# A fifth slot for the adjacency blocks, and the first block loaded in two halves

## The edit

The sixteen blocks get their places from a table. A fifth slot lies in `at_hi[:, 14:16, :]`, the place of the last two blocks' high halves; it holds blocks 4 and 9. Block 4 is therefore requested without a wait, and blocks 5 to 13 when the block five before them (for 12 and 13: 7 and 8) is done; blocks 14 and 15 wait for 10 and 11, as before. The transposed `x` of blocks 14 and 15, which lay there, goes to `zT` instead, in a copy of its own. Block 0 comes as two transfers of 512 KB from a copy of the data laid out so that each half is contiguous (`first_t`), each with its own semaphore; `columns(0)` begins on the left half, and waits for the right one ahead of its third bank. One product on ones is left out ahead of `columns(0)`.

```diff
--- before.py
+++ after.py
@@ -47,7 +47,7 @@
 X_PIECES = ((0, 2), (2, 4), (4, 8), (8, 12), (12, 16))
 
 
-def adjacency_net(nc, x, adj, adj_t, w1, small, w6, w7, out):
+def adjacency_net(nc, x, adj, adj_t, first_t, w1, small, w6, w7, out):
     N, D = out.shape
     NC = N // P
     H = w1.shape[1] // 2
@@ -167,6 +167,21 @@
 
         plus_eye = zT[:, :].rearrange("p (c n) -> p c n", c=CG)
 
+        SLOT = (0, 1, 2, 3, 4, 0, 1, 2, 3, 4, 0, 1, 2, 3, 0, 1)
+        spare_slot = at_hi[:, NC - 2:NC, :].rearrange("p c n -> p (c n)").bitcast(F32)
+
+        def raw(c):
+            return spare_slot if SLOT[c] == CG else ring[:, SLOT[c], :]
+
+        def landed(c):
+            return row_in[SLOT[c]], 16 * SLOT[:c + 1].count(SLOT[c])
+
+        def slot_before(c):
+            return max((k for k in range(c) if SLOT[k] == SLOT[c]), default=None)
+
+        def hT_of(c):
+            return zT[:, (c - NC + 2) * D:(c - NC + 3) * D] if c >= NC - 2 else hT[:, c, :]
+
         def abs_of(c):
             if c in (NC - 4, NC - 3):
                 return abs_h[c % 2]
@@ -184,7 +199,8 @@
 
         pieces = ((0, 1), (1, 2), (2, 4), (4, 8), (8, 12), (12, 16))
         x_in = [sem(f"x_in{p}") for p in range(len(pieces) - 1)]
-        row_in = [sem(f"row_in{s}") for s in range(CG)]
+        left_in = sem("left_in")
+        row_in = [sem(f"row_in{s}") for s in range(CG + 1)]
         w_first = sem("w_first")
         w_in = sem("w_in")
         w_late = sem("w_late")
@@ -257,11 +273,12 @@
                              x[a * P * D:b * P * D].rearrange("(p n) -> p n", p=P)).then_inc(x_in[p], 16)
 
             def load_columns(c):
-                sp.dma_start(ring[:, c % CG, :], adj_t[c * P:(c + 1) * P, :]).then_inc(row_in[c % CG], 16)
+                sp.dma_start(raw(c), adj_t[c * P:(c + 1) * P, :]).then_inc(landed(c)[0], 16)
 
             load_x(0)
             sp.dma_start(wts[:, 0:2 * P], w1).then_inc(w_first, 16)
-            load_columns(0)
+            for h, arrived in enumerate((left_in, row_in[0])):
+                sp.dma_start(ring[:, 0, h * (N // 2):(h + 1) * (N // 2)], first_t[h]).then_inc(arrived, 16)
             load_x(1)
             load_columns(1)
             load_x(2)
@@ -285,8 +302,9 @@
                                  [P, IT])).then_inc(tab_in[g], 16)
 
             for c in range(CG, NC):
-                sp.wait_ge(l1_mm, c - CG + 1)
-                sp.wait_ge(a_lo, c - CG + 1)
+                if slot_before(c) is not None:
+                    sp.wait_ge(l1_mm, slot_before(c) + 1)
+                    sp.wait_ge(a_lo, slot_before(c) + 1)
                 load_columns(c)
                 if c == 11:
                     tab_rows_out(0)
@@ -386,17 +404,24 @@
 
             def column_sums(c):
 
-                act.wait_ge(row_in[c % CG], 16 * (c // CG) + 16)
+                if c == 0:
+                    act.wait_ge(left_in, 16)
+                act.wait_ge(*landed(c))
+                if c in (NC - 4, NC - 3):
+                    act.wait_ge(hT_mm, 6)
                 if c >= NC - 2:
                     act.wait_ge(r_mm, 3)
-                nc.scalar.activation(abs_of(c), ring[:, c % CG, :], ACT.Abs,
+                nc.scalar.activation(abs_of(c), raw(c), ACT.Abs,
                                      accum_out=rowsum[:, c:c + 1]).then_inc(abs_done, 1)
 
             def high_halves(c):
 
                 act.wait_ge(a_scale, c + 1)
+                if c == NC - 2:
+                    act.wait_ge(l1_mm, 10)
+                    act.wait_ge(a_lo, 10)
                 act.wait_ge(z1_mm, [k for k, (a, b) in enumerate(pieces) if a <= c < b][0] + 1)
-                nc.scalar.activation(at_hi[:, c, :], ring[:, c % CG, :], ACT.Copy,
+                nc.scalar.activation(at_hi[:, c, :], raw(c), ACT.Copy,
                                      scale=ascale[:, c:c + 1]).then_inc(a_hi, 1)
 
             def tab_copy(g):
@@ -615,15 +640,18 @@
 
                 a, b = pieces[p]
                 dve.wait_ge(hT_mm, p + 1)
-                nc.vector.tensor_copy(hT[:, a:b, :], work01[:, 0:(b - a) * D].rearrange(
-                    "p (c f) -> p c f", c=b - a)).then_inc(hT_done, 1)
+                turned = work01[:, 0:(b - a) * D]
+                if p == 5:
+                    nc.vector.tensor_copy(zT[:, :], turned[:, 2 * D:4 * D])
+                    b, turned = NC - 2, turned[:, 0:2 * D]
+                nc.vector.tensor_copy(hT[:, a:b, :], turned.rearrange("p (c f) -> p c f", c=b - a)).then_inc(hT_done, 1)
 
             def low_halves(c):
 
                 dve.wait_ge(a_hi, c + 1)
                 if c >= CG:
                     dve.wait_ge(r_mm, c // CG if c < NC - 2 else 5)
-                nc.vector.scalar_tensor_tensor(out=at_lo[:, c, :], in0=ring[:, c % CG, :], scalar=ascale[:, c:c + 1],
+                nc.vector.scalar_tensor_tensor(out=at_lo[:, c, :], in0=raw(c), scalar=ascale[:, c:c + 1],
                                                in1=at_hi[:, c, :], op0=ALU.mult, op1=ALU.subtract).then_inc(a_lo, 1)
 
             def last_tab_copy():
@@ -1048,21 +1076,26 @@
                 for c in range(a, b):
                     for h in range(2):
                         last = nc.tensor.matmul(work[:, 3, (c - a) * P:(c - a + 1) * P],
-                                                hT[:, c, h * P:(h + 1) * P], W1[:, h, :], start=h == 0, stop=h == 1)
+                                                hT_of(c)[:, h * P:(h + 1) * P], W1[:, h, :], start=h == 0, stop=h == 1)
                 last.then_inc(z1_mm, 1)
 
             def first_product(c, it):
 
                 return nc.tensor.matmul(acc[:, it * IT:(it + 1) * IT], z1_of(c),
-                                        ring[:, c % CG, it * IT:(it + 1) * IT], start=c == 0, stop=c == NC - 1)
+                                        raw(c)[:, it * IT:(it + 1) * IT], start=c == 0, stop=c == NC - 1)
 
             def columns(c):
 
-                pe.wait_ge(row_in[c % CG], 16 * (c // CG) + 16)
+                if c == 0:
+                    pe.wait_ge(left_in, 16)
+                else:
+                    pe.wait_ge(*landed(c))
                 for k, (a, b) in enumerate(pieces):
                     if a == c:
                         pe.wait_ge(z1_ready, k + 1)
                 for it in range(G):
+                    if c == 0 and it == G // 2:
+                        pe.wait_ge(row_in[0], 16)
                     last = first_product(c, it)
                 last.then_inc(l1_mm, 1)
 
@@ -1210,7 +1243,7 @@
             keep_warm(1, 2)
             first_z(0)
             transposes(1)
-            keep_warm(2, 2)
+            keep_warm(1, 2)
             columns(0)
             first_z(1)
             transposes(2)
@@ -1360,6 +1393,7 @@
         "x": _np.concatenate([across(rows[m:n]).reshape(-1) for m, n in X_PIECES]),
         "adj": a["adj"],
         "adj_t": a["adj"].T,
+        "first_t": a["adj"].T[0:P].reshape(P, 2, -1).transpose(1, 0, 2),
         "w1": by_rows(a["L0_gnn_W1"]),
         "small": _np.concatenate([a["L0_gnn_W2"], a["L0_gnn_W3"], a["L0_gnn_W5"],
                                   _np.concatenate([w4, w4], axis=0)], axis=1),
```

## The program it belongs to

```python
h = relu(layernorm(x))
for W in (W1, W2, W3, W4, W5, W6):      # 256->128->128->64->128->128->256
    h = relu(adj @ (h @ W))
x = x + h
h = relu(layernorm(x))
adj_hat = adj + eye(2048)
d = adj_hat.sum(axis=1) ** -0.5
x = x + relu((d[:, None] * adj_hat * d[None, :]) @ h @ W)
```

## Baseline

| what | us |
|---|---|
| median of three timed runs | 367.71 (367.6 to 368.55) |
| the profiled execution, its own time | 367.49 |
| its span in the profile | 365.5 |
| TensorE busy in the span | 358.0 (98%) |
| VectorE / ScalarE / GpSimd busy | 172.4 / 144.9 / 38.6 |
| TensorE on the chain that ended last | 96% of the span |
| DMA on that chain | 2% of the span |

### Profiler output for the unedited kernel

One profiled execution on the slowest core, in us unless ns is written; L12 is line 12 of the kernel. 1 busy time (PEld: TensorE's weight loads), 2 busy tenths in 40 slices (PEclk: granted clock), 3 DMA queues, 4 the chain that ended last, 5 costly groups with the idle time before them and its releaser, 6 DMA issues.

```text
span 365.5 us, 4919 instructions
## 1 busy us (share of the span) xinstructions
PE 358.0 (98%) x1856; PEld 177.3 (49%) x1856; DVE 172.4 (47%) x391; ACT 144.9 (40%) x172; POOL 38.6 (11%) x85
## 2 busy tenths in 40 slices
PE   6999999999999999999999999999999999999995
PEld 5554545355444444444544444544554555545552
DVE  2687989799522154454360531156756510500102
ACT  3889899951433565545610000123142120200101
POOL 2443741100000000000003001011101000000000
PEclk9999999999999999999999999999999999999999
DMA  7976768423166556436000000000000010010101
GB/s 268 417 256 243 254 229 317 172 59 148 82 230 230 212 193 226 178 117 228 2 0 0 0 0 3 0 2 0 1 0 2 0 57 2 0 57 2 57 2 57
DMA packets 8675, 39.30 MB, mean 108 GB/s; under 512 B 848, under 2 KB 3792, under 8 KB 4560
## 3 DMA queue, kind: packets, MB, share of 16 engines
q1 hardware_dynamic: 8656, 39.03, 29.3%
HBM read 36.93 MB, written 2.10 MB: 107 GB/s over the span
## 4 chain that ended last, share of the span: by engine, by line
PE 96%; DMA 2%; DVE 1%; SPq 0%; issue 0%; ACT 0%; DVEq 0%; ACTq 0%
PE acc L1103 19%; PE acc L1104 19%; PE acc L1105 19%; PE acc L1056 15%; PE acc L1129 8%; PE acc L1134 4%; DMA ring<-in_adj_t 2%; PE work L1050 2%; PE work L1074 1%; PE acc L1146 1%; PE work L1155 1%; PE work L1153 1%; PE work L1154 1%; PE work L1036 1%; PE work L1188 1%; DVE xs L1001 0%
## 5 line engine op out<-in xcount | busy, mean ns | idle before, releaser
L1103 PE MATMUL acc<-at_lo,z_hi 128*128 128x512 f16 (+1 forms) x256 | 97.0, 379 | 0.0
L1104 PE MATMUL acc<-at_hi,z_lo 128*128 128x512 f16 (+1 forms) x256 | 97.0, 379 | 0.0
L1105 PE MATMUL acc<-at_hi,z_hi 128*128 128x512 f16 (+1 forms) x256 | 97.0, 379 | 0.0
L626 DVE SCALAR_TENSOR_TENSOR at_lo<-ring,ascale,at_hi 128x2048 f16<-128x2048 f32 x16 | 37.6, 2348 | 7.3 <-ACT at_hi L399 7.2
L1105 PEld LDWEIGHTS acc<-at_hi,z_hi 128*128 128x128 f16 x256 | 25.0, 98 | 30.2
L1103 PEld LDWEIGHTS acc<-at_lo,z_hi 128*128 128x128 f16 x256 | 25.0, 98 | 28.4 <-issue 0.4
L1104 PEld LDWEIGHTS acc<-at_hi,z_lo 128*128 128x128 f16 x256 | 25.0, 98 | 28.0
L399 ACT ACTIVATE at_hi<-ring,ascale 128x2048 f16<-128x2048 f32 x16 | 31.7, 1988 | 0.0
L1129 PE MATMUL acc<-at_hi,z_hi 128*128 128x512 f16 x128 | 31.2, 380 | 0.0
L1056 PE MATMUL acc<-ring,z_hi 128*128 128x512 f32 x64 | 29.1, 600 | 1.4 <-DMA ring<-in_adj_t 1.3
L450 ACT ACTIVATE ring<-ring 128x2048 f32<-128x2048 f32 x16 | 30.4, 1901 | 0.0
(11 more groups left out here) (227 smaller groups left out, 407.7 us busy)
## 6 DMA issues: line engine op xcount, KB each, us to landing
ring<-in_adj_t SPq DMA_DIRECT2D x16, 1024.0 KB, 4.8
ring<-in_adj SPq DMA_DIRECT2D x16, 1024.0 KB, 4.9
xs<-in_x SPq DMA_DIRECT2D x3, 512.0 KB, 14.0
out<-xs SPq DMA_DIRECT2D x3, 512.0 KB, 2.9
xs<-in_x SPq DMA_DIRECT2D x2, 256.0 KB, 4.9
tabrow<-tab_rows SPq DMA_DIRECT2D x4, 128.0 KB, 3.8
w7s<-in_w SPq DMA_DIRECT2D x1, 256.0 KB, 3.5
out<-xs SPq DMA_DIRECT2D x1, 256.0 KB, 2.2
```

The source lines that it names most:

```text
L626: nc.vector.scalar_tensor_tensor(out=at_lo[:, c, :], in0=ring[:, c % CG, :], scalar=ascale[:, c:c + 1], in1=at_hi[:, c, :], op0=ALU.mult, ...
L1103: nc.tensor.matmul(out_, zh, b, start=first, stop=False)
L1104: nc.tensor.matmul(out_, zl, a, start=False, stop=False)
L1105: return nc.tensor.matmul(out_, zh, a, start=False, stop=last)
```

## Measured

Run time stayed within half a per cent, down by 0.39%.

| | us |
|---|---|
| before, median of 12 runs | 367.69 |
| after, median of 12 runs | 366.44 (365.99 to 366.88) |
| ratio, with its 95% interval | 0.9961 (0.9951 to 0.9972) |
| profiled execution after, own time and span | 366.46, 364.4 |

The kernel became faster by 1.25 us in the medians, and by 1.43 us (0.39%) in the ratio, whose interval is 1.0 to 1.8 us. The span of the two profiled executions fell by 1.1 us.

What follows compares the result with a forecast made beforehand. The prediction took TensorE to set the end, almost without a pause from 8.45 us on. Starting block 0 1.35 us earlier, with about nothing for the slot, gave 367.71 - 1.35, or 366.3 us, range 365.6 to 367.1.

Steps and rivals of the forecast that it cites:

- faster by over 0.3%: Case for the whole kernel's time, chance 0.62; within 0.3% had 0.32 and slower 0.06.
- The gap at block 0: Before block 0's products, TensorE idled 1.27 us for a load requested at 1.63 and landed at 8.41 us.
- The left half lands at 6 to 6.5 us: Block 0's first transfer, estimated to land near the middle of the block's data, before the products start at about 7.1.
- the right one by 8.95: Block 0's right half is wanted at about 8.95 us, after two banks; the whole block landed at 8.41 before.
- Block 0 starts at about 7.1: TensorE's first block products start at about 7.1 instead of 8.45 us, bound by the scaled operand.
- a scaled operand ready at 6.98: Block 0's scaled operand is ready at 6.63 + 0.35 = 6.98 us and bounds the start of its products.
- the shift of 1.35 us: Block 0's products start earlier by 8.45 - 7.1 = 1.35 us, the whole gain in the forecast.
- One more issue on the queue: At block 1's load, the extra transfer issue could take back 0.2 or 0.3 us of the shift.
- The slot by itself: Fifth slot ends ScalarE's waits, such as 1.13 us; TensorE didn't wait there, so worth about nothing alone.
- The left-out warming product: Ahead of block 0, the product left out ends before 7.1 us either way.
- the sum: Whole kernel: 367.71 - 1.35, with a tenth more or less, gives 366.3 us.

## Afterwards

### Why the prediction held, and which of its terms were off

The prediction was 366.3 us, in a range of 365.6 to 367.1, with "faster by over 0.3%" as the likeliest case; 366.44 us was measured, 0.39% faster by the ratio.

The main cause of the measured outcome is that TensorE begins block 0 on the left half and no longer waits for the whole block. Its products started at 7.31 instead of 8.45 us in the profile. When TensorE was made to wait for both halves, with all else of the change kept, a wait of 0.84 us for the DMA was back and the time was 367.30 us, against 366.44 for the change and 366.51 for the change with one more warming product on the same chip; the ratio to the kernel before was 0.9996. In eight profiled executions of seven kernels the span is the moment at which block 0 is done plus 353.3 to 353.6 us, whatever else was changed. A smaller part of the gain, about 0.45 us of the mean (interval 0.1 to 0.8), came only with the slot, and its cause stays open.

Point by point:

- **The gap at block 0 is on the path, and a gap taken away there is kept to the end.** Right. Of the 1.14 us by which the start moved, the second layer's start kept 1.04, and the span 1.1; in a second profiled execution of the change all of 1.45 us was kept at the second layer.
- **The left half lands at 6 to 6.5 us, the right one by 8.95.** Close: about 5.9, a little ahead of the estimate, and 8.0. The estimate was later than the middle of the whole block's load, which is 5.0 (1.63 and half of 6.78), and so was the landing. In the second execution the right half came at about 8.4 us, and that too cost nothing, with a start at 7.00.
- **Block 0 starts at about 7.1, bound by a scaled operand ready at 6.98.** The mechanism is right, the size was read from one execution and is not a constant. The operand was ready at 7.16 in the profile of the change, because the small product ahead of it began 0.05 us later and its four records took 0.84 instead of 0.71 us. With 0.71 the change started at 7.00. Without the slot, with 1.22, block 0 started at 7.65, and with both warming products besides at 7.86, where they and not the operand came last. So the shift of 1.35 us was one value out of a spread: 8.45 - 7.00 = 1.45 at best in these traces, 8.45 - 7.31 = 1.14 in the first profile of the change, 8.45 - 7.65 = 0.80 without the slot. The prediction took the row of before as fixed, give or take a tenth; there the wait for the block had hidden the spread. With the slot alone, where the block is waited for whole, the small product took 1.22 us too, and the start was 8.39.
- **One more issue on the queue could take back 0.2 or 0.3 us at block 1.** It didn't: the issue took 0.43 us of the queue, but block 1 landed at 11.13 instead of 11.58 (11.54 in the second execution), and its products, at 12.03, waited for their operand and not for the load.
- **The slot by itself is worth about nothing.** In the traces, yes: with the slot alone the second layer started at 82.51, before at 82.50, although ScalarE's waits for blocks 4 and 8 were gone. The times leave room for a little: the slot alone took 367.27 us beside 367.54 for the kernel before. On top of the early start the slot shows. Of 24 runs with halves and four slots, nine were above 367.0 us, the longest 368.06; of 33 runs with halves, slot and the early start none was, the longest 366.97. The two pairs of kernels that differ in the slot alone are 0.45 us apart in the mean, 0.19 and 0.29 in the median. That the slot keeps late loads off TensorE in the long executions would fit, but no profile fell in one, so this stays open.
- **The left-out warming product is worth nothing.** Right: with two the time was 366.51 us. Without the slot, block 0 was done at 11.29 us with one product and at 11.30 with two.
- **Not in the sum: block 15's load.** It comes just in time. In the profile of the change it landed at 69.20 us, and TensorE needed 0.20 us more than before for its products from block 14 on, 5.65 for 5.45. That stretch took 5.47 to 5.65 us in five executions with the slot and 5.39 to 5.46 in three without. In the second execution of the change, with 5.54, nothing of the shift was lost by the second layer.

That the number came out so near is in part luck. The sum gave the whole gain to the start of block 0, 1.35 us, and nothing to the slot. The profiled executions are 1.03 us apart in their own time (367.49 and 366.46); the 1.43 us of the ratio has more in it, for four of the twelve runs of the kernel before took over 368 us and none of the change took over 366.88.

### What to carry to other kernels

A long wait for a first transfer can hide a spread in what runs beside it: once the wait is gone, the next term sets the start, and its duration should be taken as a range, not from the one row in which it cost nothing. Where TensorE is busy from end to end, a start moved up by a microsecond is kept nearly whole to the last instruction. Waits of other engines that don't reach TensorE, such as ScalarE's 1.13 us for block 8, took nothing off the profiled executions when they went. A profile shows one execution, though: look at the longest of the timed runs too, since it is there that the slot, which no trace rewards, seems to make a difference. To find what holds such a gain, put back only the wait and keep the transfers, as the run in which TensorE awaited both halves did.

### What the runs showed of the hardware

TensorE's small products ran at half speed at first, and the moment at which they doubled it differed between executions. The products on ones that open the kernel start at 1.96 us (1.97 in one trace), and their 12 records take 2.93 us. In the kernel before they took about 0.23 us each (12 records in 2.93 us, 2 in 0.63), while products of the same shape from 12 us on took 0.11 each (4 in 0.61, 8 in 1.05). The four records of `first_z` (the product with W1) behind the first ones took 0.71 us in four executions, 0.84 in one, and 1.22 in three. Two kernels whose TensorE instructions are the same up to there, the kernel before and the one with nothing but the halves, were on different sides (0.71 and 1.22). The granted clock reads 1.00 in every stretch between 1.9 and 9 us, so that column doesn't show the step.

The Trainium skill, page "TensorE: Matmul & The Clock Gate", Part 1, states that the array begins at 1.2 GHz, goes to 2.4 GHz under sustained work, and that the moment varies from run to run. The fall from 0.23 to 0.11 us a record, and a moment that varied, agree with that; that this clock is the cause was not tested here.

Splitting the first 1 MB transfer into two of 512 KB delayed nothing that shows behind it: block 1 landed at 11.1 to 11.5 us in the six traces with the split, against 11.58 before and 11.52 with the slot alone, where block 0 came whole.
